# A new order of steps, other queues and another buffer for early loads and stores in a two-layer conditioned transformer kernel

### What does this kernel compute?

```python
# layer 0
ada = silu(c @ ada1_w + ada1_b) @ ada2_w + ada2_b        # six vectors per sequence
x = x + gate_msa * modulate(layernorm(attention(x, mask)), shift_msa, scale_msa)
x = x + gate_mlp * modulate(layernorm(gelu(x @ fc1_w + fc1_b) @ fc2_w + fc2_b), shift_mlp, scale_mlp)
# layer 1
emb = silu(t) @ ada_w + ada_b                            # six vectors per sequence
n = layernorm(x) * (1 + scale_msa) + shift_msa
x = x + gate_msa * (gelu(n @ ssm_w1 + ssm_b1) @ ssm_w2 + ssm_b2)
n = layernorm(x) * (1 + scale_mlp) + shift_mlp
x = x + gate_mlp * (gelu(n @ ff_w1 + ff_b1) @ ff_w2 + ff_b2)
# attention: softmax over the keys that node_mask allows. Here the mask allows
# only keys among the last 256 of each sequence
```

### Which lines change?

All steps of `ORDER` stand in a new sequence; the list is replaced whole, and its first lines are shown. In the tail the new list takes the second half of a chunk before the first. The first q and k are kept for their stores in the part of `x_all` that x fills later, so x's first two loads wait for the stores and the second modulation matrix does not. Its load stands earlier in the list. The first modulation matrix (`ld/ada2`) becomes a step of the list, where before it was issued at ScalarE's start. The small vectors (`columns`) are loaded third on SyncE's queue, the masks from ScalarE, and the last part of xT after the third part of the qkv weights. All weights and x's first two chunks are loaded from ScalarE.

```diff
-BY_SYNC = ("ssm2", "ff2", "xt1")
 ORDER = [...
-    xhi/0/0 xhi/0/1 xlo/0/0 whi/q xlo/0/1 pw/q wlo/q q/0/1 xhi/1/1 pwlo/q ld/proj pw/k in/ada2 xlo/1/1 pq/0 xhi/1/0 pwlo/k whi/k ada1
...
+    xhi/0/1 xhi/0/0 xlo/0/1 whi/q xlo/0/0 pw/q wlo/q masks q/0/1 xhi/1/1 pw/k ada1 pwlo/q qhi/0/1 ld/ada2 pwlo/k pq/0 whi/v in/ada2
+    ld/proj wlo/v qlo/0/1 xhi/1/0 xlo/1/1 pq/1 qst/0/1 pqhi/0 xlo/1/0 whi/k pqlo/0 pk/0 pqhi/1 biashl pq/2 pkhi/0 ld/fc1 pklo/0 wlo/k
...
+    early_qk = x_all[:, 0:NCH * T, :].bitcast(F32R).rearrange("p (i s t) c -> p i s (t c)", i=len(EARLY), s=2)
     def qk_slot(step):
-        return hid[:, EARLY[step], :, :] if step in EARLY else qk_buf[:, TOOK[step][0], :, :]
+        return early_qk[:, EARLY[step], :, :] if step in EARLY else qk_buf[:, TOOK[step][0], :, :]
     def sync(sp):
-        sp.dma_start(column[:, :], columns).then_inc(s_column, 16)
-        sp.dma_start(mask_keys[:, :], mask[:, N - KEYS:N]).then_inc(s_mask, 16)
-        sp.dma_start(mask_bits[:, :, :], mask_bits_in).then_inc(s_mask, 16)
...
-            elif kind == "ld" and step[1] == "xt1":
-                sp.dma_start(x_all[:, T:2 * T, :], x[0, CH:2 * CH, :].rearrange("(t p) f -> p t f", p=P)).then_inc(s_x[1], 16)
-            elif kind == "ld" and step[1] in BY_SYNC:
...
     def scalar(act):
+        act.dma_start(mask_keys[:, :], mask[:, N - KEYS:N]).then_inc(s_mask, 16)
+        act.dma_start(mask_bits[:, :, :], mask_bits_in).then_inc(s_mask, 16)
         load_weights(act, ada1_raw, ada1_w, s_ada1_raw)
-        load_weights(act, ada2_raw, ada2_w, s_ada_raw[0])
...
-            elif kind == "ld" and step[1] not in BY_SYNC:
+            elif kind == "ld":
                 name = step[1]
-                if name == "adb":
+                if name == "ada2":
+                    load_weights(act, ada2_raw, ada2_w, s_ada_raw[0])
+                elif name == "adb":
+                    load_weights(act, adb_raw[:, :, :], adb_w, s_ada_raw[1])
+                elif name in ("xt0", "xt1"):
+                    c = int(name[2])
                     for was in (("qst", 0, 1), ("kst", 0, 1)):
                         act.wait_ge(*stored(was))
-                    load_weights(act, adb_raw[:, :, :], adb_w, s_ada_raw[1])
-                elif name == "xt0":
...
         @block.sync
             load_qkv(0)
+            load_column(sp)
             sp.dma_start(xT_raw[1][:, :, HALF:], xT[0, 1, :, :, HALF:]).then_inc(s_xT[2], 16)
             load_qkv(1)
+            load_qkv(2)
             sp.dma_start(xT_raw[1][:, :, 0:HALF], xT[0, 1, :, :, 0:HALF]).then_inc(s_xT[1], 16)
-            load_qkv(2)
```

More of the change, by code:

```diff
@@ L77 @@
[L77 to L120, removed]
@@ L121 @@
-    max/2/2/3/1 lo/ff/0/0/1 max/2/3/0/0 dn/ff/0/0/0 gelu/ff/0/1/0 max/2/3/0/1 hh/ff/0/1/0 s1/2/3/1 lo/ff/0/1/0 up/ff/0/1/1 max/2/3/1/0
-    max/2/3/1/1 s1/2/3/2 gelu/ff/0/1/1 s2/2/1/0/1 max/2/3/2/0 dn/ff/0/0/1 max/2/3/2/1 proj/1/1 exp/2/1/0/1/0 y/ff/0/0 exp/2/1/0/1/1
-    res/ff/0/0 hh/ff/0/1/1 mT/2/2 cen/1/1/0 out/0/0 s1/2/3/3 mhi/2/2 lo/ff/0/1/1 s2/2/1/1/0 pv/2/1/0 exp/2/1/1/0/0 mlo/2/2 max/2/3/3/0
-    md/2/2 exp/2/1/1/0/1 s2/2/1/1/1 upd/1/1/0 s1/3/0/0 qa/3/1 exp/2/1/1/1/0 dn/ff/0/1/0 max/2/3/3/1 exp/2/1/1/1/1 max/3/0/0/0 mT/2/3
@@ L125 @@
-    T1/1/0 max/3/0/0/1 mhi/2/3 dn/ff/0/1/1 T1hi/1/0 shift/2/1/0 bn/1/1/1 mlo/2/3 rstd/1/1/1 pv/2/1/1 y/ff/0/1 md/2/3 T1lo/1/0 s2/2/2/0/0
-    o/2/1 s1/3/0/1 res/ff/0/1 s2/2/2/0/1 exp/2/2/0/0/0 up/fc/1/0/0 exp/2/2/0/0/1 cen/1/1/1 out/0/1 exp/2/2/0/1/0 max/3/0/1/0 oT/2/1
-    exp/2/2/0/1/1 up/fc/1/0/1 max/3/0/1/1 on/2/1 gelu/fc/1/0/0 upd/1/1/1 s1/3/0/2 s2/2/2/1/0 s1/3/0/3 hh/fc/1/0/0 max/3/0/2/0 up/fc/1/0/2
-    gelu/fc/1/0/1 max/3/0/2/1 lo/fc/1/0/0 max/3/0/3/0 hh/fc/1/0/1 T1/1/1 max/3/0/3/1 dn/fc/1/0/0 gelu/fc/1/0/2 shift/2/1/1 T1hi/1/1
@@ L129 @@
-    hh/fc/1/0/2 lo/fc/1/0/1 T1lo/1/1 up/fc/1/0/3 lo/fc/1/0/2 dn/fc/1/0/1 exp/2/2/1/0/0 exp/2/2/1/0/1 s1/3/1/0 dn/fc/1/0/2 max/3/1/0/0
-    gelu/fc/1/0/3 max/3/1/0/1 mT/3/0 up/fc/1/1/0 hh/fc/1/0/3 mhi/3/0 lo/fc/1/0/3 mlo/3/0 md/3/0 s1/3/1/1 gelu/fc/1/1/0 s2/2/2/1/1
-    max/3/1/1/0 s1/3/1/2 dn/fc/1/0/3 qa/3/2 max/3/1/1/1 max/3/1/2/0 exp/2/2/1/1/0 pv/2/2/0 bn/2/1/0 exp/2/2/1/1/1 hh/fc/1/1/0 pv/2/2/1
-    cen/2/1/0 rstd/2/1/0 max/3/1/2/1 s1/3/1/3 lo/fc/1/1/0 o/2/2 up/fc/1/1/1 upd/2/1/0 bn/3/1/0 dn/fc/1/1/0 max/3/1/3/0 rstd/3/1/0
@@ L137 @@
-    bn/2/1/1 s2/2/3/1/1 exp/2/3/0/1/0 mT/3/2 qa/3/3 mhi/3/2 dn/ssm/1/0/0 cen/2/1/1 rstd/2/1/1 exp/2/3/0/1/1 exp/2/3/1/0/0 mlo/3/2
-    upd/2/1/1 exp/2/3/1/0/1 md/3/2 pv/2/3/0 exp/2/3/1/1/0 y/ssm/1/0 exp/2/3/1/1/1 s2/3/0/0/0 bn/3/1/1 s2/3/0/0/1 exp/3/0/0/0/0 pv/2/3/1
-    exp/3/0/0/0/1 res/ssm/1/0 rstd/3/1/1 exp/3/0/0/1/0 s2/3/0/1/0 s1/3/3/0 o/2/3 bn/4/1/0 s2/3/0/1/1 exp/3/0/0/1/1 oT/2/3 z/3/1/1
-    exp/3/0/1/0/0 rstd/4/1/0 pv/3/0/0 exp/3/0/1/0/1 max/3/3/0/0 shift/3/1/1 exp/3/0/1/1/0 T2/1/1 max/3/3/0/1 exp/3/0/1/1/1 s1/3/3/1
@@ L141 @@
-    z/4/1/0 s2/3/1/0/0 T2hi/1/1 pv/3/0/1 on/2/3 shift/4/1/0 exp/3/1/0/0/0 T3/1/0 T2lo/1/1 o/3/0 O/2/1 T3hi/1/0 oT/3/0 max/3/3/1/0 O/2/0
-    exp/3/1/0/0/1 T3lo/1/0 up/ssm/1/1/0 Ohi/2/0 on/3/0 Ohi/2/1 up/ff/1/0/0 Olo/2/0 max/3/3/1/1 Olo/2/1 proj/2/0 gelu/ssm/1/1/0
-    hh/ssm/1/1/0 lo/ssm/1/1/0 up/ff/1/0/1 bn/1/2/0 gelu/ff/1/0/0 rstd/1/2/0 dn/ssm/1/1/0 gelu/ff/1/0/1 hh/ff/1/0/0 proj/2/1 y/ssm/1/1
-    hh/ff/1/0/1 lo/ff/1/0/0 res/ssm/1/1 s1/3/3/2 bn/4/1/1 lo/ff/1/0/1 s2/3/1/0/1 dn/ff/1/0/0 max/3/3/2/0 rstd/4/1/1 max/3/3/2/1
@@ L145 @@
-    exp/3/1/0/1/0 s2/3/1/1/0 z/4/1/1 exp/3/1/0/1/1 s2/3/1/1/1 dn/ff/1/0/1 exp/3/1/1/0/0 bn/1/2/1 shift/4/1/1 exp/3/1/1/0/1 exp/3/1/1/1/0
-    T3/1/1 y/ff/1/0 rstd/1/2/1 exp/3/1/1/1/1 s2/3/2/0/0 pv/3/1/0 res/ff/1/0 T3hi/1/1 cen/1/2/0 out/1/0 pv/3/1/1 exp/3/2/0/0/0
-    exp/3/2/0/0/1 upd/1/2/0 s1/3/3/3 o/3/1 s2/3/2/0/1 max/3/3/3/0 T1/2/0 exp/3/2/0/1/0 T3lo/1/1 s2/3/2/1/0 T1hi/2/0 shift/2/2/0 oT/3/1
-    exp/3/2/0/1/1 T1lo/2/0 up/ff/1/1/0 exp/3/2/1/0/0 on/3/1 exp/3/2/1/0/1 max/3/3/3/1 up/fc/2/0/0 up/ff/1/1/1 gelu/ff/1/1/0 hh/ff/1/1/0
@@ L149 @@
-    up/fc/2/0/1 lo/ff/1/1/0 gelu/ff/1/1/1 hh/ff/1/1/1 dn/ff/1/1/0 lo/ff/1/1/1 up/fc/2/0/2 gelu/fc/2/0/0 hh/fc/2/0/0 dn/ff/1/1/1
-    gelu/fc/2/0/1 lo/fc/2/0/0 hh/fc/2/0/1 dn/fc/2/0/0 gelu/fc/2/0/2 lo/fc/2/0/1 y/ff/1/1 res/ff/1/1 hh/fc/2/0/2 lo/fc/2/0/2 up/fc/2/0/3
-    cen/1/2/1 out/1/1 upd/1/2/1 dn/fc/2/0/1 gelu/fc/2/0/3 hh/fc/2/0/3 T1/2/1 lo/fc/2/0/3 dn/fc/2/0/2 T1hi/2/1 T1lo/2/1 shift/2/2/1 mT/3/3
-    up/fc/2/1/0 mhi/3/3 mlo/3/3 md/3/3 dn/fc/2/0/3 gelu/fc/2/1/0 hh/fc/2/1/0 up/fc/2/1/1 bn/2/2/0 lo/fc/2/1/0 cen/2/2/0 rstd/2/2/0
@@ L161 @@
-    bn/1/3/1 rstd/4/2/1 dn/ff/2/0/1 z/4/2/1 rstd/1/3/1 Olo/3/0 shift/4/2/1 T3/2/1 y/ff/2/0 proj/3/0 T3hi/2/1 res/ff/2/0 T3lo/2/1 out/2/0
-    bn/1/3/0 up/ff/2/1/0 cen/1/3/0 rstd/1/3/0 up/ff/2/1/1 gelu/ff/2/1/0 upd/1/3/0 hh/ff/2/1/0 T1/3/0 lo/ff/2/1/0 gelu/ff/2/1/1 T1hi/3/0
-    shift/2/3/0 dn/ff/2/1/0 hh/ff/2/1/1 T1lo/3/0 lo/ff/2/1/1 up/fc/3/0/0 dn/ff/2/1/1 up/fc/3/0/1 gelu/fc/3/0/0 y/ff/2/1 hh/fc/3/0/0
-    res/ff/2/1 lo/fc/3/0/0 up/fc/3/0/2 gelu/fc/3/0/1 cen/1/3/1 out/2/1 hh/fc/3/0/1 upd/1/3/1 dn/fc/3/0/0 lo/fc/3/0/1 gelu/fc/3/0/2
@@ L173 @@
-    gelu/ff/3/1/0 hh/ff/3/1/0 up/ff/3/1/1 y/ff/3/0 lo/ff/3/1/0 res/ff/3/0 gelu/ff/3/1/1 dn/ff/3/1/0 out/3/0 hh/ff/3/1/1 lo/ff/3/1/1
-    dn/ff/3/1/1 y/ff/3/1 res/ff/3/1 out/3/1
+    xhi/0/1 xhi/0/0 xlo/0/1 whi/q xlo/0/0 pw/q wlo/q masks q/0/1 xhi/1/1 pw/k ada1 pwlo/q qhi/0/1 ld/ada2 pwlo/k pq/0 whi/v in/ada2
+    ld/proj wlo/v qlo/0/1 xhi/1/0 xlo/1/1 pq/1 qst/0/1 pqhi/0 xlo/1/0 whi/k pqlo/0 pk/0 pqhi/1 biashl pq/2 pkhi/0 ld/fc1 pklo/0 wlo/k
+    s1/0/0/0 pqhi/2 pk/1 max/0/0/0/0 max/0/0/0/1 k/0/1 qa/0/2 pqlo/1 pq/3 silu in/fc1 pqlo/2 khi/0/1 pkhi/1 klo/0/1 s1/0/0/1 ld/ssm1
@@ new lines @@
+    kst/0/1 pklo/1 pk/2 pqhi/3 max/0/0/1/0 s1/0/0/2 max/0/0/1/1 pkhi/2 pk/3 pqlo/3 s1/0/0/3 max/0/0/2/0 pkhi/3 q/1/0 max/0/0/2/1 in/ssm1
+    ld/adb max/0/0/3/0 ada/0/0 max/0/0/3/1 in/adb ld/ff1 ka/0/1 pklo/2 mT/0/0 q/1/1 mhi/0/0 pklo/3 qhi/1/0 mlo/0/0 qlo/1/0 s1/0/1/0
+    qhi/1/1 qa/0/3 ada/0/1 max/0/1/0/0 max/0/1/0/1 s1/0/1/1 md/0/0 qlo/1/1 s1/0/1/2 s1/0/1/3 max/0/1/1/0 v/0/0 qst/1/0 max/0/1/1/1 ada/0/2
+    max/0/1/2/0 max/0/1/2/1 v/0/1 max/0/1/3/0 ada/0/3 in/proj ld/fc2 max/0/1/3/1 vev/0/1 mT/0/1 s1/0/2/0 in/fc2 mhi/0/1 vev/0/0 s2/0/0/0/0
@@ new lines @@
+    ld/xt0 mlo/0/1 s1/0/2/1 adaE/0 md/0/1 ada/1/0 max/0/2/0/0 split/proj exp/0/0/0/0/0 rT/0 max/0/2/0/1 ada/1/1 rE/0 exp/0/0/0/0/1
+    max/0/2/1/0 mod/0 ada/1/2 max/0/2/1/1 split/fc1 qst/1/1 s2/0/0/0/1 in/ff1 s1/0/2/2 s2/0/0/1/0 exp/0/0/0/1/0 max/0/2/2/0 ada/1/3
+    exp/0/0/0/1/1 max/0/2/2/1 vec/0 exp/0/0/1/0/0 s1/0/2/3 adaE/1 exp/0/0/1/0/1 pv/0/0/0 in/xt0 max/0/2/3/0 s2/0/0/1/1 max/0/2/3/1
+    s1/0/3/0 s2/0/1/0/0 qa/1/0 exp/0/0/1/1/0 max/0/3/0/0 mT/0/2 exp/0/0/1/1/1 upb/0 max/0/3/0/1 exp/0/1/0/0/0 mhi/0/2 pv/0/0/1
@@ new lines @@
+    exp/0/1/0/0/1 mlo/0/2 md/0/2 split/ssm1 s1/0/3/1 o/0/0 s2/0/1/0/1 max/0/3/1/0 s1/0/3/2 exp/0/1/0/1/0 rT/1 ldxT/2 upb/1 max/0/3/1/1
```

(35 more changed lines are left out.)

95 lines of the change are left out of this document (64 added, 31 removed).

### Where does the old version spend its time?

One profiled execution on the slowest core, in us unless ns is written; L12 is line 12 of the kernel. 1 busy time (PEld: TensorE's weight loads), 2 busy tenths in 40 slices (PEclk: granted clock), 3 DMA queues, 4 the chain that ended last, 5 costly groups with the idle time before them and its releaser, 6 DMA issues. The chain is left out here.

```text
span 389.4 us, 7654 instructions
## 1 busy us (share of the span) xinstructions
PE 352.8 (91%) x2606; PEld 288.0 (74%) x2606; DVE 248.7 (64%) x565; ACT 231.7 (60%) x440; POOL 177.4 (46%) x185
## 2 busy tenths in 40 slices
PE   6698699999999999999999999999989999966681
...
PEclk9799656999999999999999999999999999996896
DMA  7679963546361041402001010000000000000001
GB/s 234 239 242 304 304 206 133 169 129 211 116 220 48 9 105 19 101 2 69 31 10 34 3 42 3 27 4 27 3 0 2 1 29 29 0 0 2 0 30 35
DMA packets 20182, 30.90 MB, mean 79 GB/s; under 512 B 1933, under 2 KB 12807, under 8 KB 20136
## 3 DMA queue, kind: packets, MB, share of 16 engines
...
...
## 5 line engine op out<-in xcount | busy, mean ns | idle before, releaser
L601 POOL TENSOR_TENSOR p_hid<-p_gelu,p_hid 128x512 fp32r<-128x512 f32 x56 | 73.4, 1314 | 72.0 <-ACT p_hid L771 71.7
L876 DVE TENSOR_REDUCE p_nmax<-ps 128x2 f32<-128x512 f32 x128 | 82.3, 682 | 21.1 <-PE ps L1127 18.1
L740 ACT ACTIVATE p_probs<-ps 128x512 f32<-128x512 f32 x128 | 68.5, 601 | 16.4 <-PE ps L1139 14.6
L619 POOL TENSOR_TENSOR x_all<-x_all,p_vec 128x512 f32<-128x512 f32 x32 | 41.0, 1288 | 43.7 <-DMA p_vec<-pmod_dram 20.1
L1005 PE MATMUL ps<-p_fc_hi,p_hid 128*128 128x256 f32 x256 | 52.7, 289 | 0.8 <-POOL p_hid L601 0.8
L762 ACT ACTIVATE p_gelu<-ps,p_column 128x256 f32<-128x256 f32 x64 | 26.8, 470 | 28.8 <-PE ps L1005 27.6
L1005 PEld LDWEIGHTS ps<-p_fc_hi,p_hid 128*128 128x128 f32 x256 | 41.5, 188 | 3.2 <-POOL p_hid L601 1.2
L762 ACT ACTIVATE p_gelu<-ps,p_upb_mod 128x256 f32<-128x256 f32 x48 | 20.2, 472 | 29.6 <-PE ps L1005 29.4
L1005 PE MATMUL ps<-p_m_hi,p_fc_hi 128*128 128x256 f32 x128 | 36.8, 288 | 0.0
L771 ACT ACTIVATE p_hid<-p_gelu 128x512 fp32r<-128x512 f32 x56 | 35.2, 632 | 2.0 <-PE ps L1005 0.6
L1005 PE MATMUL ps<-p_fc_lo,p_hid 128*128 128x256 f32 x128 | 36.0, 281 | 0.0
...
## 6 DMA issues: line engine op xcount, KB each, us to landing
...
```

The lines of the kernel that those rows point to most:

```text
L601: pool.tensor_tensor(hid[:, TOOK[of][0], 1, :], gelu_out[:, TOOK[("gelu",) + step[1:]][0], :], hid[:, TOOK[of][0], 0, :].bitcast(F32), ALU ...
L619: pool.tensor_tensor(tiles(m, h), tiles(m, h), vec[:, m // NCH, SHIFT[L], :].rearrange("p (o c) -> p o c", o=1).broadcast_to([P, 2, C]), A ...
L740: act.activation(probs[:, kt, 2 * p + e, :], ps[:, TOOK["s2", a, g, kt, p][e], :], ACT.Exp, scale=SCALE).then_inc(s_exp, 1)
L876: dve.tensor_reduce(nmax[:, u % 2, e, 0, at:at + 2], ps[:, TOOK["s1", a, g, j][e], :].rearrange("p (t n) -> p t n", t=2), axis=AX.X, op=AL ...
```

### How fast was the old version?

| what | value |
|---|---|
| time, median of 3 runs | 391.52 us (391.46 to 394.01) |
| the profiled execution's own time | 391.18 us |
| span of the profile | 389.4 us |
| TensorE matmuls busy | 352.8 us (91%) |
| VectorE, ScalarE, GpSimd busy | 248.7, 231.7, 177.4 us |
| DMA moved | 30.90 MB |

### What was predicted before the run?

TensorE was taken to set the pace in the middle, so gains lie before about 66 us: 3.5 + 2.7 + 4.6 + 6 = 16.8 us, of which 7.5 us was counted, giving 384 us, 8 times in 10 between 376 and 392.

### Faster or slower?

Slower: a run takes 1.9% more time than it did.

The changed kernel takes 397.98 us (median of 10 executions, 395.77 to 401.79) against 391.75 us before (median of 10, 387.56 to 396.10): a ratio of 1.0192, 95% interval 1.0139 to 1.0246. It is slower by 1.9%. The profiled execution took 397.98 us, its span is 396.3 us.

A forecast was written before the change was run, and what follows sets the result against it.

The forecast's parts named there:

- the first one: Middle of the kernel: TensorE sets the pace, busy 9 tenths at full clock, and another order of the matmuls hardly shortens it.
- the sum: Before about 66 us: 3.5 + 2.7 + 4.6 + 6 = 16.8 us that could be won.
- 7.5 of 16.8 us that could be won: Before about 66 us: 16.8 us could be won; a little under half, 7.5 us, was counted as gain.
- a deduction of a little over half: Some early gaps will move, not go, as the same bytes must come through; of 16.8 us only 7.5 us is counted.
- the 3.5 us wait for the small vectors: From 11.0 to 14.6 us TensorE stands still for the small vectors; 3.5 us could be won by loading them third.
- The half clock behind it: Behind the wait for the small vectors, 5.4 us run at a clock of 0.50, worth 2.7 us.
- the 4.6: At 42 to 48 us TensorE works 2.79 of 6 us at clock 0.50; about 4.6 us could be won.
- The 6 us at half clock from 48 to 60 us: Twice 6 us at clock 0.50, DMA share 1.0 to 1.1; about 6 us could be won.
- The other side: ScalarE's activations wait behind load issues, queries' packing comes late; new gap adds about 5 us: 396 us (over 1% slower: 0.11).
- The end: End of the kernel: nothing is won, as the last chunk keeps its chain with its two halves exchanged.
- the waits for the hidden activations on GpSimd: In the last chunk at the end: these waits, 9.4 us, stay.

### Why was the prediction wrong?

The prediction was 384 us, 376 to 392, with an early gain and nothing lost elsewhere; 397.98 us was measured, 1.9% slower. Leads and lags below compare the two kernels at the same amount of matmul work.

**The main cause.** The step that failed is the first one: "another order of the same matmuls hardly shortens" the middle was taken to mean that it could not lengthen it either, and the sum has no term for a loss there. The new order does lengthen it, by 11.7 us from 160 to 340 us. With the old start and only the rest of the list new (all steps from about 86 us on), the kernel took 403.3 us, 3.1% above the kernel before (1.8 to 4.4%); with the new start and the old rest four executions took 387.2 to 397.3 us, beside 386.2 to 395.3 us for the kernel before. The traces show it more sharply. From 160 to 340 us the changed kernel does 1310 matmuls where the one before does 1404, and 94 fewer at 0.128 us each are 12.0 us. The same stretch has 1310 with the old start too, and 1407 with the old rest. About 35 of the 94 are missing at 160 to 200 us, 34 at 200 to 240 us and 28 at 280 to 340 us; between, nothing is lost.

**What that loss is made of.** In those 180 us TensorE stands still 9.7 us (180 - 170.26) where before it stood still 3.5 us (180 - 176.52). The waits end mostly on VectorE: 3.2 us for one low part, 1.7 us for copied maxima, 2.2 us for centred and normalised tiles. The clock is 0.98 over the stretch where it was 1.00, about 3.6 us more. Half of that, the clock of 0.91 from 220 to 240 us, differs between executions: with one edit of the list at a place near 316 us the clock stayed at 1.00 there, though nothing ahead of that place had changed. These 6.2 + 3.6 = 9.8 us are most of the 11.7 us that the kernel falls behind from 160 to 340 us; the remaining 2 us are not assigned. Loads of ScalarE's function tables do not make the difference: there are 17 in this stretch in both kernels. Why the new list leaves TensorE without other work at these places stays open: that edit, which put the low part ahead of the other VectorE work, shortened the wait for it from 3.15 to 1.84 us, and the kernel was no further ahead behind it.

**The early gain.** The prediction counted 7.5 of 16.8 us that could be won, by a deduction of a little over half and not term by term; at 100 us the changed kernel is 6.1 us ahead, so the size was right, in part by luck. Term by term: the 3.5 us wait for the small vectors became 1.1 us. The half clock behind it, counted as 2.7 us, is gone (clock 1.00 from 12 to 20 us). At 42 to 48 us TensorE now works all 6 us, but still at 0.50, which is 3.0 us of full-clock work in place of 1.4: 1.6 us of the 4.6. The 6 us at half clock from 48 to 60 us stayed (0.50 and 0.57). That is 2.4 + 2.7 + 1.6 = 6.7 us. Two entries outside these terms about cancel: from 36 to 42 us the clock is now 0.50 where it was 0.95 (1.6 us less full-clock work), and from 60 to 70 us TensorE works 10.00 us at 0.83 where it worked 9.05 us at 0.73 (1.7 us more). The lead lasts because of the list: with the whole old list and the new queues and buffer the kernel is 5.0 us ahead at 20 us, 3.2 us behind at 40 us, and takes the time of the kernel before (ratio 1.0036, 0.9979 to 1.0092). The lead is not of one size: with the old rest behind the new start 2.1 us of it were left from 100 us on, where the clock had stayed at half for longer.

**The other side, as named.** The prediction saw the danger in ScalarE's queue of loads: the queries' packing would come late behind the issues and open a new gap, for 396 us. The measured time is near that number, but not for that reason: an issue takes 0.4 to 0.6 us, and the changed kernel has no such gap. With the old list and the new queues and buffer there is one: TensorE waits 6.4 us for the packed queries, up to 40.5 us, because ScalarE waits 10.1 us for a store of q to land, and not behind issues. That kernel takes 392.4 us and is no slower than the one before. The Trainium skill says in "Trainium Kernel Development and Optimization", Key Constraints, that loads issued from several engines share the same DMA engines, and that spreading them saves only the time of issuing. The run with the old list agrees in its time, with its 1.0036.

**The end.** It was forecast to win nothing, and it did not: the lag is 6.6 us at 340 us and 7.0 us at 380 us. That the waits for the hidden activations on GpSimd would stay was only half right; they fell from 9.4 to 6.5 us, and waits for VectorE's normalised tiles took their place (4.1 us in all, where it was 1.7 us).

**How it could have been seen.** The middle was read as safe because TensorE was busy at 9 tenths. A stretch that is full can hardly win, but it can lose, and the busy share hides the loss: TensorE is busy 91% of the span in both kernels, 352.8 us before and 359.5 us after for the same 2606 matmuls. The Trainium skill, "Trainium Kernel Development and Optimization", Performance Expectations, calls busy time of matmuls a bad metric for how close a kernel is to its roofline because they are pipelined; this case agrees, since from 220 to 240 us TensorE counts as busy for 20.00 us before and 18.67 us after and does 159 and 128 matmuls. That says where to look for a loss; no row of the kernel before gave its size.
